# A fused decoder layer: self-attention's part 0 shift and exponential moved behind the turns, x3's turn ahead of the queries'

**Trace summary.** One profiled execution on the slowest core, in us unless ns is written; L12 is line 12 of the kernel. 1 busy time (PEld: TensorE's weight loads), 2 busy tenths in 40 slices (PEclk: granted clock), 3 DMA queues, 4 the chain that ended last, 5 costly groups with the idle time before them and its releaser, 6 DMA issues.

```text
span 884.4 us, 26386 instructions
## 1 busy us (share of the span) xinstructions
PE 837.8 (95%) x7741; PEld 715.7 (81%) x7742; DVE 523.9 (59%) x1787; ACT 457.0 (52%) x1318; POOL 351.9 (40%) x495
## 2 busy tenths in 40 slices
PE   7799999999999999999999999988999999999993
PEld 6588777877787878787878777777999999999992
DVE  3567787778777877887778878753222222222221
ACT  2356655665566556556655665522444445555540
POOL 2234434544454345434543453312344443344431
PEclk9799999999999999999999999999999999999997
DMA  6223433443334333422222235232112111111110
GB/s 173 75 78 99 114 95 78 96 111 97 87 86 115 94 93 81 118 65 72 62 66 63 72 68 142 97 153 78 44 51 54 53 54 49 54 51 52 49 49 9
DMA packets 42398, 70.68 MB, mean 80 GB/s; under 512 B 15923, under 2 KB 27682, under 8 KB 41987
## 3 DMA queue, kind: packets, MB, share of 16 engines
q1 hardware_dynamic: 36306, 57.45, 24.4%
q0 software_dynamic: 6064, 12.89, 4.9%
HBM read 58.76 MB, written 12.46 MB: 81 GB/s over the span
## 4 chain that ended last, share of the span: by engine, by line
PE 91%; issue 2%; DVE 2%; ACT 2%; DMA 1%; SPq 0%; POOL 0%; ACTq 0%; DVEq 0%; POOLq 0%
PE pair L786 14%; PE bank L796 14%; PE bank L586 8%; PE bank L417 7%; PE bank L461 7%; PE pair L537 5%; PE bank L426 4%; PE pair L519 4%; PE pair L526 3%; PE bank L568 3%; PE bank L474 3%; PE bank L599 3%; PE bank L468 3%; PE pair L541 3%; PE pair L509 2%
## 5 line engine op out<-in xcount | busy, mean ns | idle before, releaser
L829 ACT ACTIVATE arena<-bank 128x224 f32<-128x224 f32 (+3 forms) x323 | 122.9, 390 | 161.3 <-PE bank L461 48.7
L786 PEld LDWEIGHTS pair<-arena 128*128 128x128 f32 x1120 | 132.0, 194 | 3.8 <-ACT arena L829 2.1
L786 PE MATMUL pair<-arena 128*128 128x128 f32 x1120 | 132.5, 277 | 1.6 <-ACT arena L829 1.6
L796 PE MATMUL bank<-mem,arena 128*128 x560 | 126.8, 380 | 1.5 <-ACT arena L1025 1.5
L796 PEld LDWEIGHTS bank<-mem,arena 128*128 128x128 f32 x560 | 103.7, 190 | 14.5 <-issue 1.9
L1025 ACT ACTIVATE arena<-pair,arena 128x128 f32<-128x128 f32 x280 | 76.0, 382 | 59.6 <-PE bank L796 57.9
L1435 POOL TENSOR_SCALAR arena<-arena 112x1 f32<-112x1 f32 x96 | 32.7, 341 | 170.5 <-DVE arena L1054 168.0
L903 ACT ACTIVATE probx<-pair,arena 125x448 f32<-125x448 f32 x96 | 57.3, 631 | 72.3 <-PE pair L541 72.3
L1374 DVE COPY arena<-mem 128x1024 f32 x35 | 24.3, 694 | 114.8 <-PE pair L786 113.9
L417 PE MATMUL bank<-ident,arena 112*128 112x112 f32 (+3 forms) x546 | 85.9, 271 | 6.2 <-issue 2.9
L1464 POOL TENSOR_SCALAR_AFFINE_SELECT mem<-arena 112x896 bf16<-112x896 f32 x64 | 63.0, 984 | 43.8 <-DVE arena L1117 31.0
(11 more groups left out here) (148 smaller groups left out, 1474.6 us busy)
## 6 DMA issues: line engine op xcount, KB each, us to landing
arena<-in_ctx SPq DMA_DIRECT2D x32, 375.0 KB
ctxT<-in_ctxT SPq DMA_DIRECT2D x32, 375.0 KB, 3.0
mem<-in_w SPq DMA_DIRECT2D x20, 512.0 KB, 7.9
mem<-in_w SPq DMA_DIRECT2D x2, 3072.0 KB, 13.1
mem<-in_x SPq DMA_DIRECT2D x32, 112.0 KB, 7.0
x_rows<-arena SPq DMA_DIRECT2D x32, 112.0 KB, 1.9
x_rows<-mem SPq DMA_DIRECT2D x32, 112.0 KB, 2.0
arena<-in_mask SPq DMA_DIRECT2D x32, 46.9 KB, 2.9
```

Of the source, the lines that this page charges most:

```text
L786: mm = pe.matmul(hT_ps[odd][:, k, :], w1_now[:, c, P * k:P * k + P], xsT[:, c, :], start=(c == 0), stop=(c == KC - 1))
L796: mm = pe.matmul(y_ps, hidT[:, k, :], w2[:, e, FC + k, :], start=(k == 0), stop=(k == FC - 1))
L829: return act.activation(dst, src, ACT.Copy)
```

**Timings so far.**

- time, median of 3 runs: 884.33 us (883.79 to 885.47)
- the profiled execution's own time: 886.2 us
- its span, mean granted TensorE clock: 884.4 us, 0.983
- TensorE matmuls busy: 837.8 us (95%)
- TensorE weight loads busy: 715.7 us (81%)
- VectorE busy: 523.9 us (59%)
- ScalarE busy: 457.0 us (52%)
- GpSimd busy: 351.9 us (40%)
- chain that ended last: PE 91%, issue 2%, DVE 2%, ACT 2%, DMA 1%

**Computes.**

```python
x = x + self_attention(layernorm(x))          # 16 heads of 16, softmax(q k^T / 4) v
x = x + cross_attention(layernorm(x), ctx)    # 4 query heads of 64, one k/v head, rmsnorm, rope, mask
x = x + ffn(layernorm(x))                     # router: softmax of 8 logits, argmax;
                                              # one expert: gelu(x w1 + b1) w2 + b2, times its gate
```

**Patch.** TensorE: `self_shift(S, 0)` goes from behind `self_scores` to between the turns and `router_logits`; `self_shift(S, 1)` keeps its place and is now the first of the two; `x3_turn` goes ahead of `q_turn`; the values' matmuls take part 1 first. ScalarE: `self_exp(S, 0)` goes behind `q_copy`, ahead of `x_copy`. GpSimd: the diagonal of part 1 is made first. The counts of the semaphores follow the new order.

```diff
--- before.py
+++ after.py
@@ -503,7 +503,7 @@
                 pe.wait_ge(Z["act_qT"], b + 1)
                 pe.wait_ge(Z["act_kxT"], b + 1)
                 if S_on:
-                    pe.wait_ge(Z["act_sexp"], KC * (b + 1) + 2 - u)
+                    pe.wait_ge(Z["act_sexp"], KC * (b + 1) + 1 + u)
                 for n in range(2):
                     rows = slice(GD * n, GD * n + GD)
                     mm = pe.matmul(U[u][0:T, n, 0:S], top(qxT[rows, u * T:(u + 1) * T]), top(kxT[rows, 0:S]),
@@ -521,7 +521,7 @@
 
             def self_shift(b, c):
 
-                pe.wait_ge(Z["pool_D"], KC * b + c + 1)
+                pe.wait_ge(Z["pool_D"], KC * (b + 1) - c)
                 for n in range(2):
                     mm = pe.matmul(V[c][0:T, n, 0:HQ * T], ones[0:T, 0:T],
                                    neg_diag[:, HC * c + HQ * n:HC * c + HQ * n + HQ, :], start=False, stop=True)
@@ -561,13 +561,13 @@
                 pe.wait_ge(Z["act_v"], b + 1)
                 if not isinstance(b, int) or b > 1:
                     pe.wait_ge(Z["dve_x2"], b - 1)
-                pe.wait_ge(Z["act_sexp"], KC * b + c + 1)
+                pe.wait_ge(Z["act_sexp"], KC * (b + 1) - c)
                 for o in range(KC):
                     for q in range(HQ):
                         h = HC * o + HQ * c + q
                         mm = pe.matmul(pvT_ps[HV * q:HV * q + HV, h // HQ, :], v1[:, h, :],
                                        prob[:, HC * c + HQ * (q // HT) + HT * o + q % HT, :], start=True, stop=True)
-                if c == KC - 1:
+                if c == 0:
                     mm.then_inc(Z["pe_pv"], 1)
 
             def pv_turn(b):
@@ -638,9 +638,9 @@
                 if L_on:
                     cross_max(L, 1, C_on)
                 if C_on:
+                    self_pv(C, 1)
+                if C_on:
                     self_pv(C, 0)
-                if C_on:
-                    self_pv(C, 1)
                 if Q_on:
                     router_count(Q)
                 if S_on:
@@ -665,8 +665,6 @@
                     cross_pv(L, C_on)
                 if S_on:
                     self_scores(S)
-                if S_on:
-                    self_shift(S, 0)
                 if C_on:
                     q_proj(C)
                 if L_on:
@@ -677,10 +675,12 @@
                     self_shift(S, 1)
                 if L_on:
                     out_proj(L)
-                if C_on:
-                    q_turn(C)
                 if R_on:
                     x3_turn(R, C_on)
+                if C_on:
+                    q_turn(C)
+                if S_on:
+                    self_shift(S, 0)
                 if R_on:
                     router_logits(R)
                 if N_on:
@@ -698,8 +698,8 @@
             v(0)
             spin(20)
             self_scores(0)
+            self_shift(0, 1)
             self_shift(0, 0)
-            self_shift(0, 1)
             x_turn(1)
             pe.wait_ge(Z["weights_ready"], 1)
             iteration(0, L_on=False, R_on=False, Q_on=False)
@@ -720,8 +720,8 @@
                 iteration(i)
             iteration(B - 2, N_on=False)
             cross_max(B - 2, 1, True)
+            self_pv(B - 1, 1)
             self_pv(B - 1, 0)
-            self_pv(B - 1, 1)
             router_count(B - 4)
             pv_turn(B - 1)
             cross_exp(B - 2)
@@ -885,7 +885,7 @@
                 copy(qxT[:, :], qxT_ps).then_inc(Z["act_qT"], 1)
 
             def self_exp(b, c):
-                act.wait_ge(Z["pe_sexp"], KC * b + c + 1)
+                act.wait_ge(Z["pe_sexp"], KC * (b + 1) - c)
                 act.wait_ge(Z["pe_pv"], b)
                 act.activation(prob[:, HC * c:HC * c + HC, :].rearrange("p (a h) t -> p a (h t)", a=2),
                                V[c][0:T, :, 0:4 * T], ACT.Exp, scale=HD ** -0.5).then_inc(Z["act_sexp"], 1)
@@ -950,8 +950,6 @@
                     ctx_k_copy(C)
                 if C_on:
                     ctx_v_copy(C)
-                if S_on:
-                    self_exp(S, 0)
                 if L_on:
                     enc_copy(L)
                 if C_on:
@@ -962,6 +960,8 @@
                     x3_copy(R)
                 if C_on:
                     q_copy(C)
+                if S_on:
+                    self_exp(S, 0)
                 if N_on:
                     x_copy(N)
 
@@ -1458,7 +1458,7 @@
             def diag(b):
 
                 pool.wait_ge(Z["pe_sexp"], KC * b)
-                for c in range(KC):
+                for c in reversed(range(KC)):
                     pool.wait_ge(Z["dve_smax"], KC * b + c + 1)
                     plain(pool)
                     pool.affine_select(neg_diag[:, HC * c:HC * c + HC, :],
```

More of the change, by code:

```diff
@@ L679, in iteration @@
                     out_proj(L)
+                if R_on:
+                    x3_turn(R, C_on)
                 if C_on:
                     q_turn(C)
-                if R_on:
-                    x3_turn(R, C_on)
+                if S_on:
+                    self_shift(S, 0)
                 if R_on:
```

**Estimate beforehand.** TensorE was taken to bound the kernel at 17.54 us a batch. Saving 29 x (0.45 - 0.05) = 11.6 us, less a little at the ends, gave 884.3 - 11.3 = 873.0 us, range 870.5 to 880.5.

**After the run.** Change in run time: +1.1%.

| | before | changed |
|---|---|---|
| time, median (lowest to highest) | 884.9 us (883.79 to 887.17, 4 runs) | 897.25 us (892.78 to 901.74, 4 runs) |
| ratio, 95% interval | | 1.0112 (1.0075 to 1.0148) |
| span of the profiled execution, granted clock | 884.4 us, 0.983 | 894.6 us, 0.980 |
| from the first batch's cross values to the 30th's | 507.6 us | 516.5 us |
| one batch in the steady state | 17.54 us | 17.80 us |

The account below looks back on a forecast made before the run.

Parts of the forecast that it names:

- The hole ahead of the logits: TensorE's wait before the router's logits for ScalarE's copy of x3, 0.45 us a batch, to be filled by part 0's shift.
- VectorE's chain from the output projection to the cross scores: Stretch expected about as long (0.5 us in, 0.45 us out), so VectorE, already 0.18 us late, meets the same deadline.
- The late exponential: ScalarE's moved exponential (0.92 us), claimed to end about 0.1 us before the second cross maximum needs its bank.
- The rope of k: VectorE's rotary embedding of cross-attention's keys: ended at 318.14, wanted near 318.2; margins about 0.1 us or less, 0.05 us leak expected.
- The rival named as the strongest way to slower: Late diagonal and k rope stretch, norms come late, TensorE waits 0.6 us a batch at cross scores: 889 us; slower 0.07.

**Why the prediction was wrong.**

The forecast was 873.0 us (870.5 to 880.5); the kernel took 897.25 us against 884.9 us before, 1.12% more by the estimate from the runs (0.75 to 1.48%), 1.4% by the two medians.

**The main cause.** GpSimd's diagonals now start only after the second maximum, and run beside VectorE's rope of k. Each holds up the other: the rope's last operation (L1201) took 1.22 us instead of 0.56 in every batch, and the diagonals 2.54 us instead of 1.97. TensorE asked for the result earlier than before and waited 0.49 us at k's turn, 12.6 us over 26 batches, a little more than the 11.6 us that the change saved at the logits. Behind the wait another 0.16 us is lost: before, the turns began (318.44) inside the operation ahead of them (to 318.60), behind a wait they begin with nothing in flight. The 0.65 us of both turn the 0.40 us that the rest of the change saves into a loss of 0.25 us a batch; 0.26 us was measured. With the part 0 diagonal made first again, at the first maximum, and all of the rest of the change kept, the kernel took 874.7 us. With only the diagonals of the kernel before begun late, it took 899.2 us. So the order of GpSimd's two operations decides the sign of the change.

Point by point:

- *The hole ahead of the logits (0.45 us a batch) can be filled by the part 0 shift.* Right: the wait is gone after the change. With the diagonals put back a batch takes 17.14 us instead of 17.54, which is the forecast 0.40 us a batch: 874.7 us, 12.0 us less than the kernel before run beside it, where 11.3 us less was forecast. That the sum fits so closely is in part luck: the stretch up to the output projection became 0.32 us shorter (5.66 to 5.34), not 0.5 us, and the one behind it 0.08 us shorter, not 0.05 us longer.
- *VectorE's chain from the output projection to the cross scores meets the same deadline.* Right: the stretch between them is 6.50 us after (304.36 to 310.86) and 6.58 before (319.60 to 326.18).
- *The late exponential ends about 0.1 us before it is needed.* Missed by little: it ends too late, and with the diagonals put back the chain has 0.07 us of waiting ahead of the second cross maximum, where 0.05 us a batch was allowed for all leaks.
- *The rope of k ends at 318.14, and k's turn will want it near 318.2; 0.05 us a batch leaks.* This is the step that failed. The end of the rope was taken from the trace before, where the diagonals were done (316.83) as the rope began (316.86). The prediction moved the diagonals 0.9 us later, onto the rope, and priced that only for what follows them on GpSimd, not for the engine beside them. The rope ended 0.66 us later, TensorE waited 0.49 us for it, and the stretch from the cross values to the output projection took 6.00 us instead of 5.66, 0.34 us more, where 0.5 us less was forecast.
- *The rival named as the strongest way to slower: both engines stretch, and TensorE waits 0.6 us a batch at the cross scores, 889 us.* Its cause was the true one, with a chance of 0.07; its place was not. The wait came at the first reader of the rope, k's turn, and not through the norms: the first norm's power ended at 303.92 and VectorE used it at 304.32, without a wait.

The trace before had the clue: the same small GpSimd operation (L1435) takes 0.68 us where it lies beside the rope (316.92) and 0.19 us at its other places in the batch (311.43, 322.06), and L1437 0.89 us instead of 0.55. GpSimd paid there, behind the rope's start. That a longer one, moved ahead of it, might make VectorE pay could have been suspected.

How the two block each other can be followed in part in the trace after. The second diagonal began behind the first, about when L1194 did (301.28); L1194, L1195 and L1197 kept their times (0.35, 0.25 and 0.25 us before, 0.35, 0.25 and 0.26 after), and the second diagonal took 1.60 us instead of 0.98, 0.62 more. L1201 ended 0.66 us late, 0.4 us behind the diagonals' end (302.81). L1201 waits for the three, so there is a moment without a VectorE operation, and the times fit a diagonal that goes on in it and holds back L1201 until it is nearly done: the engines taking turns by whole operations, and not a slowdown of both. No row shows the turn itself. The Trainium skill, "SBUF — State Buffer", section "Who interferes with whom", says that a VectorE operation with two SBUF inputs contends with a GpSimd one that reads SBUF, and "Issue order, not op shape, decides who blocks." The trace agrees with the first: all four operations of the rope have two SBUF inputs, and the queries' rope, with one input from PSUM (L1103), took 0.41 us after, with L1435 and L1437 of GpSimd beside it, and 0.43 before. On the order the trace says less: the records of the second diagonal and of L1194 start within 0.1 us of each other, and only the diagonal was held up there.

**The rest of the difference.** In the steady state a batch takes 0.26 us more, 7.5 us in 29 batches (8.9 us between the first batch's cross values and the 30th's, as the first and the last of these batches lost more); the medians are 12.4 us apart. The profiled execution after lost 5.2 us in the last two batches, where TensorE's granted clock was 0.50 for some 14 us (an estimate from the windows between 585 and 605 us) after a stretch in which it was busy 3.16 of 5 us; the one before had nearly the same holes without the dip. With fillers in the holes the changed kernel took 893.5 us and its spread fell from 9 to 4 us. Why the one execution dips and the next does not is left open. Dips are not the changed kernel's alone: with the diagonal of part 0 made first again the profiled execution had a clock of 0.66 from 570 to 580 us. They may be more frequent with the change: the mean clock was 0.980 or less in 3 of its 4 runs and in 6 of the 10 with the early shift ahead of k's turn, against 2 of 22 of the kernel before. But the mean also holds the start, where the clock differed too (0.69 to 0.91 from 20 to 40 us in the profiled executions), so this is a hint and not shown. The fastest runs of each kernel have the high mean clocks (0.987 to 0.991), and there the steady state explains most of the difference:

| kernel | batch, us | 29 x difference | fastest run minus 883.8 us |
|---|---|---|---|
| changed | 17.80 | +7.5 | +9.0 |
| diagonal of part 0 first again | 17.14 | -11.6 | -12.8 |
| before, diagonals late | 17.88 | +9.9 | +10.2 |
| changed, early shift ahead of k's turn | 17.50 | -1.2 | -1.8 |
| changed, tail kept busy | 17.81 | +7.8 | +7.3 |

**What to carry to other kernels.**

When work moves on one engine, look at what it will lie beside on the others, and take no duration from a trace in which the two were apart: here GpSimd's and VectorE's operations on SBUF held each other up. A deadline met by less than the length of one such operation is no margin. A new order can be right and lose all it brings by one detail of a helper engine; here, which of two diagonals comes first decided between 875 and 897 us.

**What the runs showed of the hardware.**

- An operation that is held up by the other engine in this way shows as a longer operation, not as idle time: L1201 had no idle time in front of it and a duration of 1218 to 1221 ns in all 25 batches, against 559 to 560 ns before. The list of waits thus names VectorE, never GpSimd; only the duration tells.
- Nearly the same holes in the tail's TensorE stream (busy 3.24 and 3.16 of 5 us) left the clock at 1.00 in the profiled execution before and were followed by 0.50 in the one after. The median clocks of two groups of runs are worth a look before a difference of half a percent is explained.
- A wait costs more than its own length, as the overlap with the operation ahead goes too. The three turns of k last 0.51 us behind the wait of 0.49 us (303.37), and 0.51 us where they follow without one (at 582.92 us in the tail kept busy, behind an operation that ends at 582.97), so they are not slower; but before, the five turns began 0.16 us inside the operation ahead and added only 0.52 us to the chain.
